# Mixture of experts: results scattered to token order chunk by chunk, and brought back by plain transfers

**Profiler page.** How to read it: one execution, slowest core, us unless ns; L and a number is a source line. 1 busy time by engine, 2 the same in 40 slices (tenths; PEclk the granted TensorE clock), 3 DMA queues, 4 the chain that set the end, 5 groups by cost and what they waited for, 6 DMA issues and landing times. The chain is left out here.

```text
span 7312.8 us, 87370 instructions
## 1 busy us (share of the span) xinstructions
PE 5302.0 (73%) x25217; PEld 3676.0 (50%) x25217; DVE 5146.4 (70%) x11724; ACT 1896.9 (26%) x4599; POOL 3425.1 (47%) x3444
## 2 busy tenths in 40 slices
PE   5887774555545555543989979898899899984992
PEld 2456652333333443331664434444678787773661
DVE  6767777888888877767657677777776676764333
ACT  0334442222222322212414400010222222222220
POOL 0000006777777777750000076666677676755005
PEclk8999996777777777766989989999999999985996
DMA  2100004455455555554713332233333333352223
GB/s 87 41 30 1 1 4 121 124 123 126 123 125 127 134 132 130 130 103 115 201 39 132 133 98 82 84 86 90 89 98 97 95 97 93 100 122 95 64 63 121
DMA packets 368589, 704.52 MB, mean 96 GB/s; under 512 B 62713, under 2 KB 231946, under 8 KB 361099
## 3 DMA queue, kind: packets, MB, share of 16 engines
q0 software_dynamic: 164352, 455.61, 24.5%
q1 hardware_dynamic: 203765, 243.32, 10.0%
HBM read 546.83 MB, written 151.87 MB: 96 GB/s over the span
## 5 line engine op out<-in xcount | busy, mean ns | idle before, releaser
L2091 POOL DMA_INDIRECT ag_rows<-table,row_src x1612 | 1591.0, 987 | 1658.3 <-POOLq L2975 934.4
L1160 POOL DMA_INDIRECT at_rows<-table,row_dst x1612 | 1634.1, 1014 | 491.0 <-issue 448.0
L1326 PE MATMUL at_p_a<-at_rows,at_hot 128*125 128x264 f32 x3224 | 1133.6, 510 | 1000.9 <-issue 980.7
L1326 PEld LDWEIGHTS at_p_a<-at_rows,at_hot 128*125 128x125 f32 x3224 | 706.0, 245 | 1188.4 <-issue 1049.0
L1289 DVE TENSOR_TENSOR acc<-acc,at_p_a 125x264 f32 x1612 | 686.9, 426 | 244.3 <-PE at_p_a L1326 100.9
L2201 DVE TENSOR_TENSOR mo_prod<-mo_far,mo_twice 125x256 f32<-125x256 f32 x1600 | 579.6, 418 | 51.3 <-issue 44.7
L2461 PE MATMUL mo_p_e<-ag_rows,ag_hot 128*125 128x256 f32 x1612 | 464.1, 412 | 148.9 <-DVE acc L2300 82.7
L1112 POOL PARTITION_ALL_REDUCE sb_top<-sb_top x1 | 0.4, 397 | 1104.2 <-DVE sb_top L1083 1104.2
L1276 DVE TENSOR_TENSOR at_rows<-at_rows 128x1024 f32<-128x1024 f32 x496 | 496.5, 1021 | 22.0 <-ACT at_rows L1208 21.7
L2300 DVE TENSOR_TENSOR acc<-acc,mo_p_e 125x256 f32 x806 | 336.5, 418 | 249.2 <-PE mo_p_e L2461 99.2
L2461 PE MATMUL mo_p_m<-ag_rows,ag_hot 128*125 128x256 f32 x1612 | 461.9, 411 | 41.9 <-DVE acc L2300 40.9
(11 more groups left out here) (516 smaller groups left out, 9672.6 us busy)
## 6 DMA issues: line engine op xcount, KB each, us to landing
at_wide<-node_t SPq DMA_DIRECT2D x124, 406.2 KB
moe_in<-ones SPq DMA_DIRECT2D x8, 6272.0 KB, 47.2
table<-rt_row SPq DMA_DIRECT2D x50, 1000.0 KB
at_rows<-table,row_dst POOLq DMA_INDIRECT x1612
ag_rows<-table,row_src POOLq DMA_INDIRECT x1612
acc<-moe_in SPq DMA_DIRECT2D x105, 128.0 KB, 2.1
moe_out<-acc SPq DMA_DIRECT2D x105, 128.0 KB, 1.7
table<-row SPq DMA_DIRECT2D x50, 128.9 KB
```

The costliest lines, as they stand in the source:

```text
L1160: pool.indirect_dma_start(out=rows[n % 3][:, g, :], out_offset=None, in_=m.table0, in_offset=bass.IndirectOffsetOnAxis(ap=row_i[:, n * G + ...
L1326: pe.matmul(p_a[k % BANKS][0:P, 0:TW], hot[n % 2][:, g, :], rows[n % 3][:, g, :], start=True, stop=True).then_inc(s_agg, 1)
L2091: pool.indirect_dma_start(out=rows[:, i % RING, j, :], out_offset=None, in_=m.table1, in_offset=bass.IndirectOffsetOnAxis(ap=row_i[:, 2 * ...
```

**Timings so far.**

| | before |
|---|---|
| time, median of 3 runs | 7326.57 us (7322.01 to 7328.02) |
| span of the profiled execution | 7312.8 us |
| PE / DVE / ACT / POOL busy, share of the span | 73% / 70% / 26% / 47% |
| 6800 to 6900 us (chunks): PE busy, DVE busy, POOL busy | 99.03 / 34.83 / 0.00 us of 100 |
| 7200 to 7313 us (tail): PE busy, DVE busy, POOL busy | 0.00 / 40.85 / 78.31 us of 113 |
| 7200 to 7313 us: share of the DMA engines, rate | 0.47, 146 GB/s |

**Reference program.**

```python
def _L1_ffn_ref(x, gate_w, gate_b, W1, b1, W2, b2):
    B, T, D, H, E = (16, 512, 256, 512, 8)
    xf = x.reshape(-1, D)
    N = xf.shape[0]                      # 6250 tokens
    probs = jax.nn.softmax(xf @ gate_w + gate_b, axis=-1)
    top2_vals, top2_idx = jax.lax.top_k(probs, 2)
    cw = jnp.zeros((N, E)).at[jnp.arange(N)[:, None], top2_idx].add(top2_vals)
    def step(acc, params):
        w1, bb1, w2, bb2, we = params
        h = jax.nn.gelu(xf @ w1 + bb1, approximate=False)
        return (acc + we[:, None] * (h @ w2 + bb2), None)
    out, _ = jax.lax.scan(step, jnp.zeros_like(xf), (W1, b1, W2, b2, cw.T))
    return out
...
    x = x + _L1_ffn_ref(_layernorm(x, axis=-1)[None], ...)[0]
```

**Patch.**

`moe_in` gets a 257th column that holds the number of the token (and 6250 more for the second choice), as a negative offset from a number above all, so that a filled row of zeros points at a spare row. The first choices of a group are scattered, then 6250 is added to the column in place, and the second choices follow, a group later. For each chunk VectorE makes the row numbers from that column, and GpSimd scatters the chunk's results into `moe_out`, which is now in token order. After all chunks, 20 plain transfers of five tiles each bring the results back into ten pairs of buffers (in part in the place of the experts' weights), and the addition goes over them as before. The fill of `moe_in` takes rows of 257 zeros; the fill of spare rows of `moe_out` is gone, as are VectorE's operations that made the places for the gathers.

```diff
@@ slice_weights, sync
+                sp.wait_ge(s_zero, 1)
                 for e in range(NE):
-                    sp.dma_start(m.moe_in[CAP * e:CAP * e + CAP, :].rearrange("(p a) (h c) -> p (a h) c", p=LANES, h=2),
-                                 m.ones[:, :].unsqueeze(1).broadcast_to((128, 2 * CAP // LANES, 128))).then_inc(s_fill, 16)
+                    sp.dma_start(m.moe_in[CAP * e:CAP * e + CAP, :].rearrange("(p a) c -> p a c", p=LANES),
+                                 zero[:, :].unsqueeze(1).broadcast_to((128, CAP // LANES, SW))).then_inc(s_fill, 16)
...
@@ experts
+        back_in = lambda x, g: x[0:P, 2 * BT * C * g:2 * BT * C * g + 2 * BT * C].rearrange("p (k t c) -> p k t c", k=2, t=BT)
+        back = ([back_in(flat, g) for g in range(5)]
+                + [back_in(w1[:, :, :, :].rearrange("p c e n -> p (c e n)"), g) for g in range(3)]
+                + [back_in(w2[:, :, :, :].rearrange("p e q n -> p (e q n)"), g) for g in range(2)])
...
@@ experts, sync
                         if c >= RX:
-                            sp.wait_ge(s_tc, c - RX + 1)
+                            sp.wait_ge(s_xtc, c - RX + 1)
                         sp.dma_start(xs[:, c % RX, :], m.moe_in[bass.ds(starts[c % MG], LANES), :]).then_inc(s_xs[c % RX], 16)
-                    if c >= LA:
-                        k = c - LA
-                        sp.wait_ge(s_ys, k + 1)
-                        sp.dma_start(m.moe_out[LANES * k:LANES * k + LANES, :], ys[:, k % RY, :]).then_inc(s_st[k % RY], 16)
+                sp.wait_ge(s_ys, MC)
+                for r in range(RY):
+                    sp.wait_ge(s_st[r], 16 * ((MC - 1 - r) // RY + 1))
+                for g in range(NT // BT):
+                    for k in range(2):
+                        sp.dma_start(back[g][:, k, :, :], m.moe_out[N * k + P * BT * g:N * k + P * BT * (g + 1), :]
+                                     .rearrange("(t p) c -> p t c", p=P)).then_inc(s_back[g], 16)
...
@@ experts, gpsimd
-                for n in range(NT):
-                    if n % GT == 0:
-                        pool.wait_ge(s_xn, half * (n // GT + 1))
-                        pool.wait_ge(s_in, n // GT + 1)
-                    for k in range(2):
+                def send(g, k):
+                    for n in range(GT * g, GT * g + GT):
                         pool.indirect_dma_start(out=m.moe_in, out_offset=bass.IndirectOffsetOnAxis(ap=place_in[:, k, n:n + 1], axis=0),
-                                                in_=space[:, n, :], in_offset=None).then_inc(s_scat, 16)
-                pool.wait_ge(s_place, 2)
-                for r in range(RY):
-                    pool.wait_ge(s_st[r], 16 * ((MC - 1 - r) // RY + 1))
-                for n in range(NT):
-                    r = n % RING_G
-                    if n >= RING_G:
-                        pool.wait_ge(s_fin, n - RING_G + 1)
-                    for k in range(2):
-                        pool.indirect_dma_start(out=back[:, r, k, :], out_offset=None, in_=m.moe_out,
-                                                in_offset=bass.IndirectOffsetOnAxis(ap=place[:, k, n:n + 1], axis=0)
-                                                ).then_inc(s_back[r], 16)
+                                                in_=space[:, n, :], in_offset=None).then_inc(s_scat[k][g], 16)
+
+                def second(g):
+                    ids = space[:, GT * g:GT * g + GT, C]
+                    pool.wait_ge(s_scat[0][g], 16 * GT)
+                    pool.tensor_scalar(ids, ids, float(N), None, ALU.add).then_inc(s_ids, 1)
+                    pool.wait_ge(s_ids, g + 1)
+                    send(g, 1)
+
+                for g in range(groups):
+                    pool.wait_ge(s_xn, half * (g + 1))
+                    pool.wait_ge(s_in, g + 1)
+                    send(g, 0)
+                    if g >= 1:
+                        second(g - 1)
+                second(groups - 1)
+                for c in range(MC):
+                    pool.wait_ge(s_ys, c + 1)
+                    pool.indirect_dma_start(out=m.moe_out,
+                                            out_offset=bass.IndirectOffsetOnAxis(ap=id_i[:, c % IDS:c % IDS + 1], axis=0),
+                                            in_=ys[:, c % RY, :], in_offset=None).then_inc(s_st[c % RY], 16)
...
@@ experts, vector, copy_turned
+                    at = c % IDS
+                    dve.tensor_scalar(id_i[:, at:at + 1], xs[:, c % RX, C:C + 1], float(FAR_ID), id_top[:, c:c + 1], ALU.add, ALU.min)
                     dve.tensor_copy(xtc[c % 2][:, :, :].rearrange("p c n -> p (c n)"), p_t[c % 2][:, 0:2 * LANES]).then_inc(s_xtc, 1)
```

More of the change, by code:

```diff
@@ L36 @@
 NEG = -1e30
+SW = C + 1
 R = 8
@@ L351, in sort_work @@
                     sp.dma_start(m.src_keys, keys[0][:, :]).then_inc(s_kept, 16)
-                    sp.dma_start(m.moe_out[MC * LANES:, :].rearrange("(p a) (h c) -> p (a h) c", p=LANES, h=2),
-                                 m.ones[:, :].unsqueeze(1).broadcast_to((128, 6, 128))).then_inc(s_fill, 16)
                     for k in range(SORTED):
@@ L385, in _ @@
                 sp.wait_ge(s_kept, 16)
-                sp.wait_ge(s_fill, 32)
+                sp.wait_ge(s_fill, 16)
             @block.vector
@@ L1500, in slice_weights @@
             "s_xn", "s_tr", "s_xt", "s_log", "s_sub", "s_exp", "s_sw", "s_wt", "s_swt", "s_sum"))
-        zero = sb("sl_zero", [128, C + 1], F32)
+        zero = sb("sl_zero", [128, SW], F32)
         s_zero = sem("sl_s_zero")
@@ L1574, in _ @@
                 for o in range(4):
-                    pe.matmul(p_s[o][:, 0:C + 1], zero[:, 0:128], zero[:, :], start=True, stop=False, skip_group_check=True)
+                    pe.matmul(p_s[o][:, 0:C + 1], zero[:, 0:128], zero[:, 0:C + 1], start=True, stop=False, skip_group_check=True)
                 def turn(n):
@@ L2478 @@
 CAP = -(-N // LANES) * LANES
-RX, RY, LA = 8, 6, 5
+RX, RY = 8, 6
 BIAS_AT = RX + RY
 HID_AT = BIAS_AT + 2 * NE
-BACK_AT = HID_AT + 4
-RING_G = (NT - BACK_AT) // 2
+FAR_ID = 2 * N + MC * LANES
+IDS = 16
+BT = 5
 def experts(nc, m, a, space, spare, spare_half, out):
@@ L2495, in experts @@
         b_g = sb("ex_b_g", [P, NE], F32)
[L2496 to L2500, removed]
+        xn = space[0:P, :, 0:C]
+        xs, ys = space[:, 0:RX, :], space[:, RX:RX + RY, 0:C]
+        flat = space[:, :, :].rearrange("p t c -> p (t c)")
+        b1 = flat[:, SW * BIAS_AT:SW * BIAS_AT + NE * FH].rearrange("p (e n) -> p e n", e=NE)
+        hid = [flat[:, SW * HID_AT + FH * u:SW * HID_AT + FH * u + FH] for u in range(2)]
+        back_in = lambda x, g: x[0:P, 2 * BT * C * g:2 * BT * C * g + 2 * BT * C].rearrange("p (k t c) -> p k t c", k=2, t=BT)
+        back = ([back_in(flat, g) for g in range(5)]
+                + [back_in(w1[:, :, :, :].rearrange("p c e n -> p (c e n)"), g) for g in range(3)]
+                + [back_in(w2[:, :, :, :].rearrange("p e q n -> p (e q n)"), g) for g in range(2)])
         xt = [sb(f"ex_xt{u}", [128, 2, 2 * P], F32) for u in range(2)]
@@ L2520, in experts @@
         num_i = sb("ex_num_i", [P, NE], I32)
-        base = sb("ex_base", [P, NE], F32)
-        place = sb("ex_place", [128, 2, NT], I32)
+        id_i = sb("ex_id_i", [128, IDS], I32)
+        id_top = sb("ex_id_top", [128, MC], F32)
         cw = sb("ex_cw", [P, 2, NT], F32)
@@ L2538, in experts @@
         p_u = p_g
-        s_g, s_w, s_tri, s_xn, s_tr, s_xt, s_gate, s_logit, s_sub, s_exp, s_sel, s_pre, s_place, s_scat = (
+        s_g, s_w, s_tri, s_xn, s_tr, s_xt, s_gate, s_logit, s_sub, s_exp, s_sel, s_pre, s_place, s_ids = (
             sem("ex_" + x) for x in ("s_g", "s_w", "s_tri", "s_xn", "s_tr", "s_xt", "s_gate", "s_logit", "s_sub", "s_exp",
-                                     "s_sel", "s_pre", "s_place", "s_scat"))
+                                     "s_sel", "s_pre", "s_place", "s_ids"))
         s_b1, s_tc, s_xtc, s_h, s_hid, s_gelu, s_u, s_ht, s_y, s_ys, s_fin, s_out = (sem("ex_" + x) for x in (
@@ L2548, in experts @@
         groups, half = NT // GT, GT // 2
+        s_scat = [[sem(f"ex_s_scat{k}{g}") for g in range(groups)] for k in range(2)]
         s_xs = [sem(f"ex_s_xs{r}") for r in range(RX)]
         s_st = [sem(f"ex_s_st{r}") for r in range(RY)]
-        s_back = [sem(f"ex_s_back{r}") for r in range(RING_G)]
+        s_back = [sem(f"ex_s_back{g}") for g in range(NT // BT)]
         pairs = NT // 2
@@ L2569, in _ @@
                 sp.dma_start(b2[:, :, :], a["L1_ffn_b2"].rearrange("(o e) c -> o e c", o=1).broadcast_to((128, NE, C))).then_inc(s_w, 16)
-                sp.wait_ge(s_scat, 32 * NT)
+                for g in range(groups):
+                    for k in range(2):
+                        sp.wait_ge(s_scat[k][g], 16 * GT)
                 sp.dma_start(b1, a["L1_ffn_b1"].rearrange("(o e) n -> o e n", o=1).broadcast_to((128, NE, FH))).then_inc(s_b1, 16)
@@ L2573, in _ @@
                 starts = {}
-                for c in range(MC + LA):
+                for c in range(MC):
```

(43 more changed lines are left out.)

**Effect.** The kernel now needs 1.2% more time.

The changed kernel takes 7414.72 us in the median (7404.82 to 7425.98, 4 runs) against 7324.5 us of the kernel before in the runs beside it: a ratio of 1.0119, 95% interval 1.0107 to 1.0131. By that ratio it is slower by some 87 us (the two medians lie 90 us apart), and its profiled span of 7402.7 us stands 89.9 us above the one of before.

The account below looks back on a forecast made before the run. TensorE was taken to bound the chunk loop, GpSimd's hundred gathers to pace the old tail, and transfers the new one. 7326.6 us less 66 for the tail plus 10 for the dispatch gave about 7271 us, range 7252 to 7292.

Parts of the forecast that it names:

- the price of the tail: After the last chunk's result: returns 44 us plus outputs 22 us at 290 GB/s, tail ending near 7247, 66 us saved.
- forecast end of 7257 us: End of the profiled span: tail ending near 7247 us, with the chunks starting 10 us later because of the dispatch.
- the strongest way to slower: Zero fill: 1,028-byte rows halve its rate, 177 us become 354, time about 7407 us; slower overall was given 0.04.
- The chunk loop was to cost nothing: Experts' chunk loop, TensorE-bound: stores on idle GpSimd cost nothing, 1.3 us per indirect transfer against some 4.1 per chunk.
- The dispatch: Scatters into `moe_in`: split groups idle GpSimd some 6 us once, five additions add about 4 us; ends 10 us later.
- The last scatter was to be over: Start of the tail: last chunk's result made at 7173.4 us, scattered by about 7177.
- VectorE was to need 48 us for the sums: Tail additions: VectorE, unhindered, does a tile in 0.96 us, 48 us in all, mostly beside the returns and outputs.
- The gain that was forecast: In the tail: 66 us saved by plain return transfers; faster by over 0.2% was given 0.91.

**Why the prediction was wrong.**

The forecast was 7271 us, faster; the kernel took 7414.72 us, slower than before by a ratio of 1.0119 (1.0107 to 1.0131).

**The main cause: plain transfers over 125 partitions run on five of the sixteen transfer engines.** The step that failed is the price of the tail, the stretch from the last chunk's result to the end. It took the rate from the fill of `moe_in` in the kernel before, 290 GB/s with every engine busy, and asked 44 us for 12.8 MB of returns (the results brought back by plain transfers) and 22 us for 6.4 MB of outputs. That fill goes over 128 partitions, while the returns and outputs go over 125. They moved 115 to 120 GB/s at an engine share of 0.34, so the returns took 102.7 us and the outputs, queued behind them, 53.5 us and 11 us to land. The tail became 170 us where 139 was to be beaten and about 74 was forecast. That is 97 of the 146 us by which the profiled span (7402.7 us) missed the forecast end of 7257 us, and nearly all the rest is the second cause. With nothing changed but the cut of the same transfers into 112 and 13 partitions, the share rose to 1.0 or 1.1, the tail fell by 93 us, and the kernel took 7312.88 us, level with before (ratio 0.9991, 0.9982 to 1.0001). With a cut of the returns into 115 and 10 they stayed at 103.9 us and a share of 0.35, so the cutting as such is not what helps. The trace counts the engines, if its small packets are read as one closing packet for each engine at work: 150 of them for the 30 transfers over 125 partitions, five each, and 870 when all were cut into 112 and 13, which is 30 x (16 + 13).

In "DMA: Bandwidth & Descriptors", section "Why a DMA increments its semaphore by 16 and not by 1", the Trainium skill states the rule: a transfer uses the largest number of engines up to 16 that divides the slowest dimension on both sides. By that rule 125 and 115 have 5 engines, 112 has 16 and 13 has 13. The trace agrees: its counts of small packets give these numbers, and the share of 0.34 over 125 partitions is 0.30 to 0.33 of the 1.02 to 1.12 that it reads with every engine busy, where 5/16 is 0.31.

Before, this was hidden. GpSimd's gathers, 2.5 us for a tile, set the pace of the 139 us tail, and the ten outputs, themselves over 125 partitions, were spread over it: SyncE issued one in 0.26 us, against 5.3 us after. The change put thirty such transfers end to end.

**The second cause: the fill of `moe_in` with rows of 1,028 bytes.** The prediction named this as the strongest way to slower, and set it aside: half the rate, 354 us, 137 us past the stage's end. It did occur, in part. The fill ran at 173 to 192 GB/s and TensorE waited 52.66 us instead of 5.85 for a weight whose transfer stands behind it in SyncE's queue; the experts' first positions came 46.0 us later, about half of the loss of 89.9 us between the profiled spans. With the same bytes filled in pieces of 1,024 bytes on multiples of 512, and the tail left as it was, the kernel took 7357.02 us (ratio 1.0048), the fill ran at 345 GB/s and the wait was 5.93 us. With pieces of the same size that start where rows of 257 numbers put them it took 7398.14 us at 182 to 193 GB/s. So it is the place where a written piece starts that costs the rate. What failed here is the weight: the layout of a tensor was judged by the stage that uses it, and its effect on the fill, which ended only some 40 to 60 us ahead of need, was given a chance of a few per cent.

In "DMA: Bandwidth & Descriptors", section "How a descriptor splits into AXI transactions", the Trainium skill says that a descriptor which doesn't start on a multiple of 256 bytes begins with a transaction from the boundary below; it speaks there of bytes that are fetched and not used. Carried over to a written piece of 1,024 bytes, that would be five transactions in place of four, an estimate of a quarter more from this page of the Trainium skill. The fall from 345 to about 190 GB/s is far more, so that rule isn't the whole of it, and what else happens on the write was not tried. The two runs also differ in the distance from one partition's bytes to the next one's (50,176 and 50,372 bytes), which was not tried by itself.

**What held.** The chunk loop was to cost nothing: with GpSimd's scatters and VectorE's added operation in it, it took 2.8 us more, over 105 chunks. The dispatch (the scatters into `moe_in`) was to end 10 us later relative to its positions: 10.3 us, with one idle time of 7.9 us on GpSimd where some 6 was forecast. The last scatter was to be over some 4 us after the last result: SyncE issues the first return 2.9 us after it (7235.3 against 7232.5). VectorE was to need 48 us for the sums: where the returns were cut into 112 and 13 it follows them, and they take 47.6 to 48.9 us.

With the fill in even pieces, returns and outputs cut into 112 and 13 and the rest of the change as it is, the kernel took 7260.77 us, 0.9924 of before (0.9908 to 0.9941). The gain that was forecast was there; the form of the transfers had taken it. That 7271 over 7326.6 is the same ratio is in part luck: between the profiles the tail became 61.5 us shorter and not 66, the chunk loop took 2.5 us more and not nothing, and the stretch ahead of the experts, for which the forecast had no term, was 6.0 us shorter.

**What to carry to other kernels.**

Before a rate read from one transfer is used for another, compare their shapes: how the count of partitions divides decides how many engines work (five small packets for each transfer over 125 or 115, sixteen over 112), so cut 125 rows into 112 and 13; laying them out in 128 is another way, not tried here. A DMA share that stays at one level while a queue is full (0.34 here) is the sign, and long issue times of the queue are then its back-pressure, not its cost. And when a tensor's row gets wider by one number, look at every transfer that writes the tensor, the fills in other stages too: where their pieces start can decide their rate (345 or some 190 GB/s here), and one may end just ahead of something.

**What the runs showed of the hardware.**

- Writes to memory in pieces of 1,024 bytes ran at 345 GB/s where every such piece started on a multiple of 512 bytes, and at 182 to 193 GB/s where the starts moved by 196 bytes, modulo 1,024, from partition to partition; pieces of 512 bytes on such multiples had run at 290 GB/s. The engines' share showed 1.04 and 1.13, busy in both cases.
- The same uneven fill of 1,028 bytes moved 173 to 192 GB/s in one run and 204 to 210 in another, and the wait behind it was 52.66 and 20.22 us. A cost that only shows beyond a slack varied far more here than the rate that makes it.
- Transfers over 112 and 13 partitions reached 240 to 246 GB/s where they read the results and 324 GB/s where they wrote the output, both at a share above 1; over 125 partitions both directions moved 115 to 122 GB/s. So the step from 5 engines to 16 and 13 shortened the returns from 102.7 to 47.6 us and the outputs from 53.5 to 21.9 us, a little over twice and not three times.
- The same output transfer, over 125 partitions, held SyncE's queue for 0.26 us where the transfers came one by one and for 5.3 us where thirty followed each other.
